# Per-column scales turned in 32x32 blocks by VectorE and placed by DMA instead of TensorE transposes, in an attention and FFN kernel on one core

## The chip, the cores and the metric

The kernel runs on one core of one Trainium2 chip. The metric is the time of one execution on the device in microseconds (us). TensorE is called PE in the profile, VectorE is DVE, ScalarE is ACT, GpSimd is POOL and SyncE, which only issues DMAs here, is SP.

## What is computed

The input x has 8 sequences of 512 rows and 128 columns, all in fp32. Four layers follow one another, each with a residual: attention a (16 heads of 8, attention *between the heads of one row*), an FFN, attention b (a linear attention over buckets of 64 rows), and the same FFN again.

```python
# a: scores between heads of the same row
scores = einsum('bshd,bstd->bsht', Q, K) / sqrt(8); out = einsum('bsht,bstd->bshd', softmax(scores), V)
# b: q softmaxed over its 8 values, k = exp(k), sums over buckets that came before
attn = einsum('bhnsd,bhnde,bhns->bhnse', q, context, 1 / max(den, 1e-6))
# ffn: 8 heads of 64, full softmax attention over the 512 rows, output weighted by a gate
s = sigmoid(x @ Ws); scores = zeros_like(s) with the top 3 of 8 of s kept
attn = softmax(q k^T / 8); out = attn @ v
proj = out @ Wo[h] + bo[h]; y = sum over h of proj * scores[..., h]
x = x + a(layernorm(x)); x = x + ffn(layernorm(x)); x = x + b(layernorm(x)); x = x + ffn(layernorm(x))
```

## The kernel before

Every sequence goes through the FFN twice, so there are 16 FFN jobs, one per *period*. A period works through 32 *units* (8 heads by 4 row tiles of 128). The places 0 to 31 of a period name the unit beside which other work is put; a job that began in one period goes on in the next, so its places run from 0 to 63 (place 40 is place 8 of the following period). Beside periods 0 to 6 runs layer a of a later sequence, beside periods 6 to 14 layer b. The five engines have one instruction stream each, and the order in every stream is written out by hand through these places.

**A unit.** TensorE makes the scores of unit u+2 in two fp32r passes (an fp32r operand keeps fewer bits, so a value is split into a high and a low part; L1418, L1419), VectorE takes the negated row maximum (`max_step`, L1008), ScalarE the exponential with the row sum (`exp_step`, L764), TensorE turns the 128x512 block by four transposes (`turn_step`, L1426), and ScalarE copies it from PSUM to `probs_t` (`move_step`, L770). Three score banks and two banks for turned blocks let the engines run some two units apart.

**A pair of heads.** `pv_step` (L1441) multiplies all of `probs_t` by v into the bank `heads_out`. The result has channels on partitions and rows along the free dimension, so each of its columns has to be multiplied by gate / row sum of that row. That scale lies with rows on partitions: VectorE takes the reciprocal (`recip_step`, L1013), GpSimd multiplies by the gate and spreads it over 128 columns (`scale_w`, L624), TensorE turns it by four transposes into the bank `misc` (L1396), ScalarE copies it to `scale_t` (L733), and VectorE multiplies (`out_step`, L1019). The names "3-", "0", "1", "2" in the tables of places are the pairs; "-" means the previous job, "+" the next.

**The rest of an FFN job.** q, k and v come through `misc` in three fp32r passes each (`split_product`, L1369 to L1371); ScalarE copies the high part and VectorE subtracts it for the low part (`lower_parts`, L975). SP places q and k where the scores need them by 8 DMAs a pair (`place_rows`). The gate's logits are four tiles of three fp32r passes of 8 columns. `gate_step` (L982 to L991) is in two parts, between which GpSimd marks ties (`gate_marks`). The gate is turned by four transposes (L1392). `wo_step` sums the output projection in the bank `side`: per tile an fp32 matmul of gate and bias (L1452) and four of the heads (L1454). TensorE's fp32 matmul shows as two records of the profile, a transpose or an fp32r pass as one.

**Layer a** puts its products, 2048 elements a partition per tile, on GpSimd (L483 for scores, L490 for values), in two buffers. VectorE sums them in halves (`a_scores_sum` L1060, `a_values_sum` L1094), takes a maximum and subtracts it (`a_softmax`, L1073 and L1074), sums, and normalises (L1107). **Layer b** makes q, k and v in fp32 (`side_qkv`, L1477), sums contexts (`b_sums`) and masks them on GpSimd (`b_mask_step`). The middle periods of both kinds run in hardware loops (`Fori`), the others are straight code.

## Time and profile before

| | us |
|---|---|
| median of 3 runs | 1212.51 |
| lowest, highest | 1211.49, 1212.54 |
| the profiled execution | 1212.49 |
| its span, first to last instruction | 1210.7 |
| mean granted clock of TensorE | 0.976 of 2.4 GHz |

The page gives busy time by engine, the chain of waits that ended last, and groups of instructions by line. Durations of neighbouring matmuls overlap, since they are pipelined; what one holds the engine for is read from start to start. A first-half period (layer a beside the FFN) and a second-half period (layer b beside it) are read apart, because different engines set their length.

### The profile page before, as it was taken

The page shows a single profiled execution, that of the slowest core. Times are in us where ns is not written, and L with a number is a line of the kernel's source. Part 1 is how long each engine was busy: PE and PEld are TensorE (multiplying, and loading weights), DVE is VectorE, ACT ScalarE, POOL GpSimd, SP SyncE. Part 2 cuts the span into 40 slices and gives each one's busy share as a digit, 9 for nine tenths or more (in the row PEclk, how much of TensorE's full clock was granted, in tenths as well). Part 3 has the DMA queues.
Part 4 walks back from the last instruction along what each step waited for, and adds up shares of the span by engine and source line. Part 5 has one row for each costly group of instructions (what it writes and reads, how often), then busy time and mean ns, then how long its engine had stood idle before and what let it go on. Part 6 is the DMA issues. An engine that isn't in the chain of part 4 may idle for free.

```text
span 1210.7 us, 21089 instructions
## 1 busy us (share of the span) xinstructions
PE 1112.8 (92%) x6568; PEld 783.7 (65%) x6568; DVE 856.8 (71%) x1663; ACT 848.5 (70%) x2002; POOL 445.4 (37%) x280
## 2 busy tenths in 40 slices
PE   3258999898999989899999999999999999999998
PEld 1145567575766757566776777677677767767675
DVE  7898886969779696986656666665666657565543
ACT  4056776767678677767868786886868688686774
POOL 7754955838386593840212112021211202121100
PEclk8579999999999999999999999999999999999999
DMA  4013232233233133233323332332343233234340
GB/s 122 0 44 82 49 88 69 62 87 80 57 80 84 46 87 87 52 79 87 74 58 87 87 72 58 95 82 56 87 95 81 51 93 87 54 85 96 88 96 10
DMA packets 56597, 88.85 MB, mean 73 GB/s; under 512 B 8552, under 2 KB 15216, under 8 KB 56560
## 3 DMA queue, kind: packets, MB, share of 16 engines
q1 hardware_dynamic: 56560, 88.38, 31.0%
q8 instruction: 20, 0.33, 0.1%
q14 instruction: 17, 0.14, 0.0%
...
## 4 chain that ended last, share of the span: by engine, by line
PE 70%; DVE 18%; issue 5%; ACT 4%; POOL 1%; DVEq 0%; DMA 0%; ACTq 0%; POOLq 0%
PE heads_out L1441 15%; PE turned L1426 14%; PE scores L1418 8%; PE scores L1419 7%; PE side L1454 4%; DVE neg_max L1008 4%; DVE a_s L1060 4%; PE misc L1369 3%; PE misc L1371 3%; PE misc L1370 3%; PE side L1477 3%; DVE s_o L1094 3%; ACT probs L764 2%; PE misc L1396 1%; PE side L1465 1%
## 5 line engine op out<-in xcount | busy, mean ns | idle before, releaser
L1008 DVE TENSOR_REDUCE neg_max<-scores 128x1 f32<-128x512 f32 x512 | 343.8, 680 | 139.3 <-PE scores L1419 139.2
L764 ACT ACTIVATE probs<-scores,neg_max 128x512 f32<-128x512 f32 x512 | 356.4, 696 | 69.5 <-DVE neg_max L1008 68.1
L770 ACT ACTIVATE probs_t<-turned 128x512 f32<-128x512 f32 x512 | 308.3, 602 | 93.3 <-PE turned L1426 90.9
L1426 PE MATMUL turned<-ident,probs 128*128 128x128 f32 x2048 | 312.6, 275 | 23.6 <-ACT probs L764 22.3
L1426 PEld LDWEIGHTS turned<-ident,probs 128*128 128x128 f32 x2048 | 247.9, 141 | 93.7 <-ACT probs L764 45.9
L624 POOL TENSOR_TENSOR scale_w<-gate,recip 128x512 f32<-128x512 f32 x63 | 65.9, 1046 | 543.5 <-DVE recip L1013 426.4
L1418 PE MATMUL scores<-k_lo,q_rows 128*128 128x512 f32 x512 | 259.1, 506 | 6.0 <-DVE k_lo L975 5.1
L1441 PE MATMUL heads_out<-probs_t,v_sb 128*64 128x512 f32 x1008 | 230.2, 598 | 0.0
L1419 PE MATMUL scores<-k_twice,q_rows 128*128 128x512 f32 x512 | 203.5, 398 | 0.0
L1441 PEld LDWEIGHTS heads_out<-probs_t,v_sb 128*64 128x64 f32 x1008 | 66.8, 136 | 117.8 <-issue 116.0
L1418 PEld LDWEIGHTS scores<-k_lo,q_rows 128*128 128x128 f32 x512 | 97.8, 191 | 68.5 <-issue 55.4
L490 POOL TENSOR_TENSOR a_prod<-a_p,s_qkv 128x2048 f32<-128x2048 f32 x27 | 125.7, 4671 | 15.8 <-DVE s_o L1094 14.6
L483 POOL TENSOR_TENSOR a_prod<-s_qkv 128x2048 f32<-128x2048 f32 x26 | 121.2, 4671 | 27.5 <-DVE a_s L1060 16.7
L764 ACT ACTIVATION_READ_ACCUMULATOR probs<-scores,neg_max 128x1 f32 x512 | 108.1, 211 | 0.0
L1419 PEld LDWEIGHTS scores<-k_twice,q_rows 128*128 128x128 f32 x512 | 98.7, 193 | 7.9
L1019 DVE TENSOR_TENSOR out_t<-heads_out,scale_t 128x512 f32<-128x512 f32 x63 | 43.0, 683 | 60.4 <-PE heads_out L1441 60.4
L1094 DVE TENSOR_REDUCE s_o<-a_prod 128x64 f32<-128x1024 f32 (+1 forms) x55 | 73.5, 1336 | 0.0
L1060 DVE TENSOR_REDUCE a_s<-a_prod 128x128 f32<-128x1024 f32 (+1 forms) x54 | 71.6, 1326 | 0.0
L738 ACT ACTIVATE q_hi<-misc 128x512 fp32r<-128x512 f32 x63 | 37.6, 596 | 40.0 <-PE misc L1371 40.0
L733 ACT ACTIVATE scale_t<-misc 128x512 f32<-128x512 f32 x64 | 37.9, 592 | 39.5 <-PE misc L1396 39.5
L975 DVE TENSOR_TENSOR q_lo<-misc,q_hi 128x512 fp32r<-128x512 f32 x63 | 43.4, 689 | 29.5 <-ACT q_hi L738 28.6
L1454 PE MATMUL side<-wo,out_t 128*128 128x128 f32 x480 | 63.4, 275 | 0.0
...
## 6 DMA issues: line engine op xcount, KB each, us to landing
q_rows<-q_hi SPq DMA_DIRECT2D x126, 256.0 KB, 3.7
...
q_rows<-q_lo SPq DMA_DIRECT2D x126, 128.0 KB, 3.7
out_dram<-x_all SPq DMA_DIRECT2D x7, 256.0 KB, 2.5
x_all<-in_L_attn_a_x_dram SPq DMA_DIRECT2D x2, 256.0 KB, 3.2
...
probs_t<-in_L_ffn_Wq_dram SPq DMA_DIRECT2D x1, 256.0 KB
wo<-in_L_ffn_Wo_dram SPq DMA_DIRECT2D x1, 256.0 KB
```

What stands on the lines that cost most here:

```text
L483: return engine.tensor_tensor(dst.rearrange("p (h t d) -> p h t d", h=AH, t=AH), q.to_broadcast([P, AH, AH, AD]), k.to_broadcast([P, AH, A ...
L490: return engine.tensor_tensor(dst.rearrange("p (h d t) -> p h d t", h=AH, d=AD), w.to_broadcast([P, AH, AD, AH]), v.to_broadcast([P, AH, A ...
L764: nc.scalar.activation(probs[:, u % 4, :], scores[u % 3][:, :], ACT.Exp, bias=neg_max[:, u:u + 1], accum_out=row_sum[:, u:u + 1]).then_inc ...
L770: nc.scalar.activation(probs_t[:, h % 4, :, t * P:(t + 1) * P], turned[u % 2][:, :].rearrange("p (c q) -> p c q", c=NT), ACT.Copy)\
L1008: nc.vector.tensor_reduce(neg_max[:, u:u + 1], scores[u % 3][:, :], AX.X, ALU.max, negate=True)\
L1060: ins = nc.vector.reduce_sum(a_s[:, t * AH:(t + 1) * AH, :][:, heads, :], src.rearrange("p (h t d) -> p h t d", h=AH, t=AH)[:, heads, :, : ...
L1094: ins = nc.vector.reduce_sum(s_o[:, t, :].rearrange("p (h d) -> p h d", h=AH)[:, heads, :], src.rearrange("p (h d t) -> p h d t", h=AH, d= ...
L1418: nc.tensor.matmul(dst, q_rows[:, p % 2, a, 1, q], k_lo[:, p % 2, :], start=True, stop=False)
L1419: nc.tensor.matmul(dst, q_rows[:, p % 2, a, 0, q], k_twice[:, p % 2, a, :], start=False, stop=True).then_inc(scores_ready, 1)
L1426: last = nc.tensor.transpose(tile_of(turned[u % 2], c), probs[:, u % 4, c * P:(c + 1) * P], ident[:, :])
L1441: last = nc.tensor.matmul(heads_out[a * FD:(a + 1) * FD, :], v_sb[:, c, h * FD:(h + 1) * FD], probs_t[:, h % 4, c, :], start=(c == 0), sto ...
L1454: last = nc.tensor.matmul(tile_of(side, t), out_t[:, p, t * P:(t + 1) * P], wo[:, p, :], start=False, stop=(p == NP - 1))
```

## The change

- The scales no longer go through TensorE. `scale_step` on VectorE multiplies reciprocals and gate (8 values a partition) into a 128x128 tile that is otherwise zero and turns it in 32x32 blocks. SP writes the two rows of each of four groups of partitions to DRAM (`scale_out`, two DMAs), waits for them, and reads them back spread over 64 partitions each (`scale_in`). GpSimd's product and ScalarE's copy are gone. Only the very last pair still takes the old way.
- The gate is put three times side by side (high, low, high part), turned in blocks by VectorE and placed by four DMAs (`place_gate`). The bias is split likewise into rows of `bo_rows`, and gate by bias is one fp32r matmul per tile instead of one in fp32.
- The logits take two fp32r passes instead of three: the weights' high and low parts stand side by side (16 columns), and the two exponentials are multiplied afterwards.
- Layer b's q, k and v take three fp32r passes instead of one fp32 matmul; VectorE makes the low part of the turned x (place 16), and the weights are split once by GpSimd.
- Of layer a, GpSimd takes the subtraction of the maximum (`a_subtract`), the normalisation (`a_normalise`), and an addition that halves the product of the last value tile before VectorE sums it.
- All `Fori` loops become straight code, periods 0 to 6 and 7 to 15 get tables of their own, and most places are new. `x_all` has 8 slots instead of 16.

```diff
--- before.py
+++ after.py
...
-        MISC_SLOTS = {0: "q1", 2: "k1", 4: "scale3-", 5: "v0", 6: "v1", 7: "v2", 8: "v3", 9: "q2", 11: "k2", 13: "scale0", 15: "q3", 17: "k3", 18: "gate_t", 19: "scale1", 20: "xt+", 23: "logits+", 24: "q0+", 26: "k0+", 28: "scale2"}
-        PV_SLOTS = {3: ("3-", (0, 1, 2, 3)), 13: ("0", (0, 1, 2, 3)), 19: ("1", (0, 1, 2, 3)), 26: ("2", (0, 1, 2, 3))}
-        RECIP_SLOTS = {0: "3-", 7: "0", 17: "1", 22: "2"}
-        OUT_SLOTS = {6: "3-", 17: "0", 19: "1", 30: "2"}
-        WO_SLOTS = {13: (0,), 14: (1, 2), 15: (3,)}
-        WO_ADD = 15
-        GATE_SLOTS = (3, 9)
-        NORM_SLOT, XN_SLOT = (13, 16)
...
-        A_NORM, A_XN, A_XT, A_QKV = 13, 13, 16, (17, 18, 21, 23)
-        A_SCORES = (21, 22, 23, 24, 25, 26, 27, 28)
-        A_VALUES = (30, 31, 33, 35, 36, 37, 38, 39)
-        A_SOFTMAX, A_EXP, A_SUMS, A_RECIP = (24, 29), (26, 29), (31, 34), 36
-        A_NORMALISE, A_OT, A_FC, A_ADD = 40, 41, 43, 43
...
+        FIRST_PLACES = Places(
+            misc={0: "q1", 2: "k1", 4: "v0", 6: "v1", 7: "v2", 8: "v3", 9: "q2", 11: "k2", 15: "q3", 17: "k3", 20: "xt+", 23: "logits+", 24: "q0+", 26: "k0+"},
+            pv={1: "3-", 13: "0", 21: "1", 26: "2"}, scale={0: "3-", 11: "0", 15: "1", 24: "2"}, out={7: "3-", 18: "0", 21: "1", 29: "2"},
+            wo={14: (0, 1, 2), 15: (3,)}, wo_add=15, gate=(1, 8), marks=5,
+            place_gate=16, norm=13, rstd=15, xn=16, store=24)
+        SECOND_PLACES = Places(
+            misc={0: "q1", 2: "k1", 4: "v0", 6: "v1", 7: "v2", 8: "v3", 9: "q2", 12: "k2", 15: "q3", 17: "k3", 20: "xt+", 22: "logits+", 24: "q0+", 26: "k0+"},
+            pv={3: "3-", 13: "0", 19: "1", 27: "2"}, scale={2: "3-", 12: "0", 20: "1", 23: "2"}, out={7: "3-", 16: "0", 23: "1", 29: "2"},
+            wo={12: (0,), 14: (1,), 15: (2, 3)}, wo_add=15, gate=(2, 8), marks=9,
+            place_gate=15, norm=14, rstd=16, xn=18, store=17)
...
+        A_NORM, A_XN, A_XT, A_QKV = 13, 14, 16, (17, 19, 21, 22)
+        A_SCORES = (20, 20, 22, 23, 25, 26, 26, 28)
+        A_VALUES = (30, 31, 33, 33, 35, 38, 38, 38)
+        A_MAX, A_EXP, A_SUMS, A_RECIP = (24, 29), (26, 30), (35, 36), 36
+        A_OT, A_FC, A_ADD = 42, 43, 43
...
+        B_NORM, B_XN, B_XT, B_XT_LO, B_QKV = 13, 14, 16, 16, (18, 20, 22, 24)
         B_MAX, B_EXP, B_SOFTMAX, B_QT = 25, 25, 25, 29
-        B_CTX, B_SUM, B_ATT, B_OUT = (31, 32, 36), (31, 34, 35), (37, 39), (38, 39)
+        B_CTX, B_SUM, B_ATT, B_OUT = (31, 33, 36), (31, 35, 38), (38, 39), (38, 39)
         B_OT, B_FC, B_ADD = 41, 43, 43
...
-        G_REST_VALUES = (32, 36, 36, 39)
-        G_MASKS = (34, 34, 35, 37, 39, 39, 39)
+        REST_SCORES, REST_SOFTMAX, REST_EXP = {2: 33, 3: 34}, {1: 34}, {0: 34, 1: 35}
+        REST_VALUES, REST_SUMS, REST_RECIP, REST_NORMALISE = (35, 38, 41, 42), (37, 38), 38, 42
+        REST_OT, REST_FC, REST_ADD = 42, 44, 43
...
+        G_SPLIT = 15
+        G_SIDE_RSTD, G_SCORES, G_VALUES = 9, (17, 21, 21, 21), (26, 32, 32, 32)
+        G_SUBTRACT, G_NORMALISE = (21, 27), 38
+        G_REST_VALUES = (34, 34, 37, 38)
+        G_MASKS = (37, 37, 37, 37, 37, 37, 37)
+        TREE_SCORES, TREE_VALUES = (), (3,)
...
+            def scale_out(n, p):
+                k = n * NP + p
+                sp.wait_ge(scale_turned_ready, k + 1)
+                if k >= 2:
+                    sp.wait_ge(scale_t_ready[p % 2], 16 * (k // 2))
+                for a in range(2):
+                    sp.dma_start(scale_rows[p % 2, a].rearrange("(i c) -> i c", i=QUADRANTS),
+                                 scale_turned[a:P:QUADRANT, p % 2, :]).then_inc(scale_rows_ready, 16)
+            def scale_in(n, p):
+                k = n * NP + p
+                sp.wait_ge(scale_rows_ready, 32 * (k + 1))
+                if k >= 2:
+                    sp.wait_ge(heads_scaled, k - 1)
+                src = scale_rows[p % 2]
+                sp.dma_start(scale_t[:, p % 2, :], bass.AP(src.tensor, src.offset, [[T, 2], [0, FD], [1, T]]))\
+                    .then_inc(scale_t_ready[p % 2], 16)
+            def place_gate(n):
+                sp.wait_ge(gate_turned_ready, n + 1)
+                sp.wait_ge(f_x_done, n)
+                for i in range(QUADRANTS):
+                    sp.dma_start(gate_t[0:3 * FH, :].bitcast(fp32)
+                                 .rearrange("p (t i q) -> p t i q", t=NT, i=QUADRANTS)[:, :, i, :],
+                                 gate_turned[i * QUADRANT:i * QUADRANT + 3 * FH, :]
+                                 .rearrange("p (t q) -> p t q", t=NT)).then_inc(gate_t_ready, 16)
...
+            def period(p):
+                for u in range(UNITS):
+                    if u - 1 in p.at.scale and runs(p.phase, p.at.scale[u - 1]):
+                        s, pair = seq_of(p.n, p.at.scale[u - 1])
+                        scale_out(s, int(pair))
...
                     .then_inc(s_rstd_ready, 1)
...
-                pool.wait_ge(gate_ready, n + 1)
-                nc.gpsimd.tensor_tensor(
-                    scale_w[:, :, :, :],
-                    gate[:, :, 2 * p:2 * p + 2].rearrange("p t (a o) -> p t a o", o=1).to_broadcast([P, NT, 2, FD]),
-                    recip[:, :, :].rearrange("p a (t o) -> p t a o", o=1).to_broadcast([P, NT, 2, FD]),
-                    ALU.mult).then_inc(scale_ready, 1)
...
+                v = summed_view(prod_of(m, kind, t), kind)
+                n = v.shape[-1] // 2
+                nc.gpsimd.tensor_tensor(v[:, :, :, 0:n], v[:, :, :, 0:n], v[:, :, :, n:2 * n], ALU.add)\
+                    .then_inc(a_prod_ready, 1)
...
+            def a_subtract(m, g):
+                pool.wait_ge(a_max_ready, (m - A_AHEAD) * 2 + g + 1)
+                rows = slice(g * 2 * AH, (g + 1) * 2 * AH)
+                nc.gpsimd.tensor_tensor(a_s[:, rows, :], a_s[:, rows, :],
+                                        a_max[:, rows].rearrange("p (h o) -> p h o", o=1)
+                                        .to_broadcast([P, 2 * AH, AH]), ALU.subtract).then_inc(a_s_ready, 1)
+            def a_normalise(m):
+                pool.wait_ge(a_prod_used, pool_products(m) + (2 * NT + 2))
+                pool.wait_ge(a_rec_ready, m + 1)
+                o = s_o[:, :, :].rearrange("p t (h d) -> p (t h) d", d=AD)
+                nc.gpsimd.tensor_tensor(o, o, a_rec[:, :].rearrange("p (h o) -> p h o", o=1)
+                                        .to_broadcast([P, NT * AH, AD]), ALU.mult).then_inc(s_o_ready, 1)
...
@@ -688,10 +839,10 @@
             a_scores_step(1, 2)
             a_scores_step(1, 3)
             period(first_period())
-            with pool.Fori(0, A_LOOP) as k:
+            for k in range(0, A_LOOP):
                 period(a_period(k))
...
-                    links.link(nc.vector.tensor_scalar(g_den[:, :, :], g_exp[:, :, :], 1.0, None, ALU.add))
+                    links.link(nc.vector.tensor_tensor(g_den[:, :, :], g_exp[:, :, 0, :], g_exp[:, :, 1, :], ALU.mult))
+                    links.link(nc.vector.tensor_scalar(g_den[:, :, :], g_den[:, :, :], 1.0, None, ALU.add))
                     links.link(nc.vector.reciprocal(g_sig[:, :, :], g_den[:, :, :]))
...
+                    ins = nc.vector.scalar_tensor_tensor(out=gate[:, :, :], in0=g_rank[:, :, :], scalar=TOPK - 0.5,
+                                                         in1=g_sig[:, :, :], op0=ALU.is_lt, op1=ALU.mult)
+                    ins.then_inc(gate_ready, 1)
+                    dve.wait_ge(gate_ready, n + 1)
+                    links.link(nc.vector.tensor_copy(gate_parts[:, :, 0:3:2, :], gate[:, :, :].rearrange(
+                        "p t (o h) -> p t o h", o=1).to_broadcast([P, NT, 2, FH])))
+                    links.link(nc.vector.tensor_tensor(gate_parts[:, :, 1, :], gate[:, :, :],
+                                                       gate_parts[:, :, 0, :].bitcast(fp32), ALU.subtract))
+                    if n:
+                        dve.wait_ge(gate_t_ready, QUADRANTS * 16 * n)
+                    ins = nc.vector.transpose(gate_turned[:, :], gate_parts[:, :, :, :].rearrange(
+                        "p t k h -> p (t k h)").bitcast(fp32))
+                    ins.then_inc(gate_turned_ready, 1)
...
-            def recip_step(n, p):
+            def scale_step(n, p):
+                k = n * NP + p
                 dve.wait_ge(exp_done, n * UNITS + PAIR * (p + 1))
+                dve.wait_ge(gate_ready, n + 1)
+                if k:
+                    dve.wait_ge(scale_turned_ready, k)
+                else:
+                    dve.wait_ge(scale_cleared, 2)
                 nc.vector.reciprocal(recip[:, :, :], row_sum[:, PAIR * p:PAIR * (p + 1)]
                                      .rearrange("p (a t) -> p a t", a=2)).then_inc(recip_ready, 1)
+                dve.wait_ge(recip_ready, k + 1)
+                nc.vector.tensor_tensor(scale[:, :, 0:2], gate[:, :, 2 * p:2 * p + 2],
+                                        recip[:, :, :].rearrange("p a t -> p t a"), ALU.mult).then_inc(scale_ready, 1)
+                dve.wait_ge(scale_ready, k + 1)
+                if k >= 2:
+                    dve.wait_ge(scale_rows_ready, 32 * (k - 1))
+                nc.vector.transpose(scale_turned[:, p % 2, :], scale[:, :, :].rearrange("p t c -> p (t c)")).then_inc(scale_turned_ready, 1)
             def out_step(n, p):
                 dve.wait_ge(heads_ready, n * NP + (p + 1))
-                dve.wait_ge(scale_t_ready, n * NP + (p + 1))
-                nc.vector.tensor_tensor(out_t[:, p, :], heads_out[:, :], scale_t[:, :], ALU.mult)\
+                dve.wait_ge(scale_t_ready[p % 2], 16 * ((n * NP + p) // 2 + 1))
+                nc.vector.tensor_tensor(out_t[:, p, :].rearrange("p (t i q) -> p t i q", t=NT, i=QUADRANTS),
+                                        heads_out[:, :].rearrange("p (t i q) -> p t i q", t=NT, i=QUADRANTS),
+                                        scale_t[:, p % 2, :].rearrange("p (i t q) -> p t i q", t=NT, i=QUADRANTS),
...
+                if m >= A_AHEAD:
+                    nc.vector.reduce_max(top[:, rows], a_s[:, rows, :], AX.X).then_inc(a_max_ready, 1)
+                    return
...
+                    if e == B_XT_LO:
+                        dve.wait_ge(b_xt_hi_ready, m + 1)
+                        nc.vector.tensor_tensor(b_xt_lo[:, :], side[:, :], b_xt_hi[:, :].bitcast(fp32), ALU.subtract)\
+                            .then_inc(b_xt_lo_ready, 1)
                     if e == B_MAX:
...
-                        last = split_product(misc[:, t * FH:(t + 1) * FH], tile_of(xt_hi, t), tile_of(xt_lo, t),
-                                             ws_hi[:, :], ws_lo[:, :])
-                if name == "gate_t":
-                    pe.wait_ge(gate_ready, s + 1)
-                    for t in range(NT):
-                        last = nc.tensor.transpose(misc[0:FH, t * P:(t + 1) * P], gate[:, t, :], ident[:, :])
-                if name[:5] == "scale":
-                    pe.wait_ge(scale_ready, s * NP + (int(name[5]) + 1))
-                    for t in range(NT):
-                        last = nc.tensor.transpose(tile_of(misc, t),
-                                                   scale_w[:, t, :, :].rearrange("p a d -> p (a d)"), ident[:, :])
+                        dst = misc[:, 2 * t * FH:2 * (t + 1) * FH]
+                        nc.tensor.matmul(dst, tile_of(xt_hi, t), ws_both[:, :, :].rearrange("p k h -> p (k h)"),
+                                         start=True, stop=False)
+                        last = nc.tensor.matmul(dst[:, 0:FH], tile_of(xt_lo, t), ws_both[:, 0, :],
+                                                start=False, stop=True)
...
+                        pe.wait_ge(bo_placed, 3 * 16)
                     pe.wait_ge(heads_scaled, n * NP)
-                nc.tensor.matmul(tile_of(side, t), gate_t[:, t * P:(t + 1) * P], bo[:, :], start=True, stop=False)
...
+                if layer == "b":
+                    if t == 0:
+                        pe.wait_ge(b_xt_lo_ready, m + 1)
+                        if m == 0:
+                            pe.wait_ge(b_w_split, 1)
+                    split_product(side[:, 0:3 * C], tile_of(b_xt_hi, t), tile_of(b_xt_lo, t), b_w_hi[:, :], b_w_lo[:, :])\
+                        .then_inc(side_full, 1)
+                    return
...
```

## Rows read from the trace of the kernel before

**Rows 1.** The page: busy time, share and instructions of each engine.
```profile
PE 1112.8 (92%) x6568; PEld 783.7 (65%) x6568; DVE 856.8 (71%) x1663; ACT 848.5 (70%) x2002; POOL 445.4 (37%) x280
```

**Rows 2.** Busy time by stretch: stretch, us, then each engine, PEclk, DMA share, GB/s.
```profile
322.25:394.07 71.82, 67.29 (x396) 46.46 (x394) 59.63 (x108) 52.08 (x124) 45.54 (x18) 1.00 0.31 73
...
818.14:888.38 70.24, 69.81 (x428) 50.07 (x426) 44.42 (x102) 52.93 (x126) 11.52 (x17) 1.00 0.33 78
...
1028.80:1099.00 70.20, 69.78 (x428) 50.06 (x426) 44.28 (x101) 52.93 (x126) 11.52 (x16) 1.00 0.34 79
```

**Rows 3.** TensorE's timeline, a second-half period: start, us (these overlap), what.
```profile
892.55 0.39 PE L1452 MATMUL side<-bo,gate_t 128*128 128x128 f32 x2
892.77 1.06 PE L1454 MATMUL side<-wo,out_t 128*128 128x128 f32 x8
...
900.70 0.81 PE L1477 MATMUL side<-b_w,s_xt 128*128 128x384 f32 x2
...
901.58 0.40 PE L1419 MATMUL scores<-k_twice,q_rows 128*128 128x512 f32 x1
...
903.90 0.60 PE L1396 MATMUL misc<-ident,scale_w 128*128 128x128 f32 x4
904.34 0.60 PE L1426 MATMUL turned<-ident,probs 128*128 128x128 f32 x4
904.87 3.65 PE L1441 MATMUL heads_out<-probs_t,v_sb 128*64 128x512 f32 x16
...
911.91 0.60 PE L1426 MATMUL turned<-ident,probs 128*128 128x128 f32 x4
...
912.58 0.40 PE L1419 MATMUL scores<-k_twice,q_rows 128*128 128x512 f32 x1
912.82 0.17 PE L1369 MATMUL misc<-ws_lo,xt_hi 128*128 128x8 f32 x1
...
914.07 0.66 PE L1426 MATMUL turned<-ident,probs 128*128 128x128 f32 x4
```

**Rows 4.** Chain of waits in order of time, a first-half period: start, us, what.
```profile
350.05 0.25 PE misc L1371
...
385.05 0.50 PE misc L1369
```

**Rows 5.** VectorE's timeline, the same period and the next one's start.
```profile
353.63 0.92 DVE L1074 TENSOR_TENSOR a_s<-a_s,a_max 128x512 f32<-128x512 f32 x1
...
365.15 1.21 DVE L1094 TENSOR_REDUCE s_o<-a_prod 128x64 f32<-128x1024 f32 x1
366.27 0.68 DVE L1008 TENSOR_REDUCE neg_max<-scores 128x1 f32<-128x512 f32 x1
366.87 0.67 DVE L1082 TENSOR_REDUCE a_sum<-a_p 128x32 f32<-128x512 f32 x1
...
373.96 0.58 DVE L982 TENSOR_SCALAR g_den<-g_exp 128x32 f32<-128x32 f32 x1
...
387.81 0.19 DVE L991 SCALAR_TENSOR_TENSOR gate<-g_rank,g_sig 128x32 f32<-128x32 f32 x1
...
392.44 0.86 DVE L931 BATCH_NORM_STATS2 f_stats<-x_all 128x6 f32 x4
```

**Rows 6.** GpSimd's timeline in the same period.
```profile
368.94 1.04 POOL L624 TENSOR_TENSOR scale_w<-gate,recip 128x512 f32<-128x512 f32 x1 [0.45 <-DVE recip L1013]
369.94 4.57 POOL L490 TENSOR_TENSOR a_prod<-a_p,s_qkv 128x2048 f32<-128x2048 f32 x1
```

**Rows 7.** Line 982 in the whole span: shortest, median, longest in ns.
```profile
L982 DVE TENSOR_SCALAR g_den<-g_exp x16: 170/172/3021, 77.2 to 1143.9; 128x32 f32<-128x32 f32 x16
```

**Rows 8.** The page: DMA queue, and one kind of DMA (us to landing).
```profile
q1 hardware_dynamic: 56560, 88.38, 31.0%
...
out_dram<-x_all SPq DMA_DIRECT2D x7, 256.0 KB, 2.5
```

**Rows 9.** SP's timeline: issue of DMAs.
```profile
335.38 0.59 SPq L531 DMA_DIRECT2D k_twice<-k_hi  x1
```

390 lines of the change are left out of this document (237 added, 153 removed).

## Prediction

> **What bounds the kernel now.** I read the page's busy line first: TensorE is busy 92% of the span, VectorE 71%, ScalarE 70% [rows 1]. The average hides two stages, so the second view was the busy time period by period [rows 2]. A period of the second half (layer b beside the FFN) lasts 70.24 us and TensorE is busy for 69.81 of them; a period of the first half (layer a beside it) lasts 71.82 with TensorE at 67.29, VectorE at 59.63 and GpSimd at 45.54. The second half is TensorE's; whatever leaves its stream there leaves the time. The third view was the chain of waits inside a first-half period: after a matmul group that ends at 350.3 it runs through VectorE until TensorE takes it back at 385.05 [rows 4], some 35 us, in places 24 to 31 and 0 to 9. The rest is TensorE's. The granted clock is 1.00 (2.4 GHz) in every steady period [rows 2], so no clock is to be won back.
>
> **What leaves TensorE.** Start-to-start differences in TensorE's timeline are the prices [rows 3]. Four transposes of 128x128: 904.34 - 903.90 = 0.44 us. A period has four such groups for the scales and one for the gate; all five go: 2.2 us. Logits: twelve small matmuls from 912.82 to 914.07, 0.104 each; four go: 0.4. Bias: 892.77 - 892.55 = 0.22 for the two records that one fp32 matmul makes; in fp32r it is one record, as the 512-column fp32r matmuls are. One record cannot cost under zero nor, here, over 0.22; I take 0.11, half: four tiles save 0.44 (bounds 0 to 0.9). Together **3.05 us a period**. Layer b's q/k/v: an fp32 matmul with 384 columns holds TensorE for 901.58 - 900.70 less the scores matmul between them (fp32r, 512 columns: 912.82 - 912.58 = 0.24), 0.64; three fp32r passes of 384/512 of 0.24 are 0.54; four tiles save 0.4 (bounds -0.3, if each pass has the price of a 512-column one, to 0.4). So a b period sheds **3.45 us**. A plain slot there costs 912.82 - 911.91 = 0.91, so this is nearly four slots of work.
>
> The Trainium skill (VectorE: DVE Perf Modes, "The three transpose paths") says VectorE's transpose stays within 32x32 blocks and is not a full 128x128 one; that is why the change has to place its blocks by DMA, and no row here prices that instruction. Its figure of 311 ns (bf16, 128x128) would leave my sum as it stands.
>
> **What ScalarE sheds** is four copies of 512 elements a period and one for the gate; it is at 52.93 of 70.24 in a b period [rows 2] and binds nowhere for long, so I count nothing.
>
> **What VectorE gains.** Per pair of heads a product of 8 elements and a 128-element transpose. Small operations take 0.19 to 0.2 us, a 128-element statistic 0.86/4 = 0.22, a 512-element operation 366.87 - 366.27 = 0.60 [rows 5]. The transpose lies between 0.1 and 0.6; I take 0.25 by the 128-element row. With two links of a few hundredths the step costs 0.55 more than the reciprocal it had (bounds 0.3 to 0.9), 2.2 a period. The gate gains a product, a copy, a subtraction and a transpose: 1.2 (0.8 to 2). Layer b's lower part x_lo is one 512-element operation, 0.6. In b periods this is about 4 us on an engine with 26 us free [rows 2]: hidden. In a periods VectorE loses the two subtractions (0.9 each), the normalisation (0.60), and half of the last value tile's two reductions (366.27 - 365.15 = 1.12 each, to 0.6): 3.4, against 3.4 gained. So it is a draw in sum; what counts is where.
>
> **The VectorE stretch of an a period.** Before, places 24 to 9: 30 operations of 0.60 (18 maxima, 5 lower parts, 2 outputs, 2 sums, 2 maxima of a, 1 normalisation) 18.0; 13 half-tile reductions of 1.12, 14.6; two subtractions 1.8; gate 2.3; reciprocals 0.8: 37.5 us, against the 35 of the chain. After, one score reduction moves to place 20, another to 20, and pair 1's heads stand at place 21, so VectorE catches up under 3.6 us of TensorE work and the stretch runs from place 22 to 9: 31 x 0.60 = 18.6; 12 x 1.12 = 13.4; two halved reductions 1.2; two scale steps 1.3; gate 3.6; reciprocal 0.5: 38.6. The other twelve places are TensorE's: before, 71.8 - 37.5 = 34.3 for fourteen; less places 22 and 23 (two slots 1.8, q/k/v 0.65, logits 1.25), less two scale groups, gate and bias (1.75): 28.8. Sum 67.4; I add 0.6 for the hand-overs: **68.0, 3.8 less than before**.
>
> **GpSimd** sheds four scale products of 1.04 and gains two subtractions and a normalisation of the same 512 elements and one addition of half a product (4.57 / 2) [rows 6]: 4.2 against 5.4 on 45.5 of 68: it does not bind. Its order matters below.
>
> **SP's queue.** Each pair adds three DMAs, each gate four. An issue costs up to 0.6 us [rows 9], so some 8 us a period more on a queue that issues 32 of them now. In SP's order `scale_out` stands ahead of the next q or k, `scale_in` behind it; a k placed late would hold the scores. Cover for a scale: from place 20 to 23, the tightest (pair 1, second half), TensorE still has the heads (3.6 [rows 3]) and three slots with the turned x, two q/k/v tiles and logits, 8.6 us; the chain is two issues 1.1, a landing 2.5 (an output of 256 KB takes that [rows 8]), an issue 0.5, a landing 2.5: 6.6. Hidden. If the cover is gone, VectorE waits at `out_step`, and the maxima behind it wait too. Loops turned into straight code I count at zero: the stretch that leads out of the loop into code that is straight already (1028.80 to 1099.00) takes the same 70.20 us as those inside it [rows 2].
>
> **The sum**, against the profiled execution (span 1210.7, time 1212.5, the median of the runs): seven b periods x 3.45 = 24.2; the period after them and the last, without b's q/k/v, 3.05 each = 6.1; five a periods x 3.8 = 19; the period of the turn 4.2; the first period, half bound by VectorE, 1; the start pays two memsets and one copy, -0.5. That is 54.0. I give back 1.5 for new waits where TensorE has less to hide latency with: 52.5. **1160 us.** With everything else as forecast the unknown prices (bias, b's passes, transposes) move this by -12 to +21 (bias 0.44 x 16 either way; q/k/v up to 0.7 x 7 dearer; in six a periods two scale steps and the gate 0.9 us cheaper to 1.5 dearer).
>
> **Rivals.**
> (1) *A port wait takes the a half's gain.* `g_den`, a one-source TENSOR_SCALAR in SBUF, takes 0.17 in the median and 3.02 once; in the a period shown it takes 0.58 and ends at 374.54, where GpSimd's product (369.94 + 4.57 = 374.51) ends [rows 5 to 7]. So it waits for a running GpSimd operation. The Trainium skill (GPSIMD Engine Reference, "Key points") says that GpSimd shares its SBUF interfaces with VectorE's two-port modes; the trace agrees, with these numbers. The change moves the gate's first part from place 3 to place 1. Counted from a's second maximum at place 29, GpSimd has 0.7 + 0.1, a subtraction 1.05, a product 4.6: it starts the next product at 6.45; VectorE reaches `g_den` at about 6.75. By these sums it misses the gap by 0.3 us, which is less than their error, and would wait up to 4.3. Then six a periods gain nothing: **1185**.
> (2) *The a half does better:* if VectorE's stretch shrinks to TensorE's work, an a period falls to 66 and less: **1146**.
> (3) *Slower: the way through DRAM.* `scale_in` reads two rows and writes 128 partitions. If it runs on two DMA engines instead of sixteen, each moves 64 packets; a packet takes 31.0% x 16 x 1210.7 / 56560 = 0.106 us [rows 8], so 6.8 us beside the 2.5: a landing of 9.3. Past a landing of 4.5 us the tightest place stalls; at 9.3 it stalls 4.8 us in each of 8 periods (38), k placed behind it comes 2 to 3 us late (20), and the first half loses about 3 us in 6 periods beside its gain (18): 1160 + 76 = **1236**. Slower than before from a landing of about 8 us. For it: nothing in the trace has such a shape. Against: DMA engines are a third busy. The Trainium skill (DMA: Bandwidth & Descriptors, "Why a DMA increments its semaphore by 16 and not by 1") says a DMA is split over the largest number up to 16 that divides the slowest dimension of both sides, which is two here; no run so far shows it.
> (4) *The change doesn't do what it says:* fp32r records that save nothing on bias and q/k/v: 1168, inside the range.
>
> **How the numbers follow.** Forecast with its unknown prices 0.50, port wait 0.25, better 0.10, DRAM way in full 0.07, in part (1190 to 1215) 0.05, anything else 0.03. The range 1144 to 1190 takes the first three. 0.2% is about what a measurement of this kernel can tell from no change. Faster 0.91, same 0.01, slower 0.08.
>
> **What would show it.** No `misc<-ident,scale_w` groups but one; 384-column fp32r passes near 0.18 apart; bias records near 0.11; b periods of 66.8, a periods of 68. Right on the a half if `g_den` stays near 0.2, wrong if near 4. `scale_t` landings under 4.5 us and no wait of `out_step` on a DMA; if the b periods are not shorter by 3 us, the step on TensorE's stream is wrong.

## The result, and the profile after

| | before | after |
|---|---|---|
| median, us | 1212.33 (4 runs) | 1302.49 (4 runs) |
| lowest, highest | 1211.49, 1212.54 | 1301.24, 1305.20 |
| span of the profiled execution | 1210.7 | 1299.5 |
| mean granted clock, of 2.4 GHz | 0.976 | 0.936 |

The ratio is 1.0748, 95% interval 1.0729 to 1.0767: 90 us slower, where 52 less were forecast. One execution of e5 below (1213.81 us) was in a slower state of the program and is left out of its median. The page of the kernel after (busy time, the DMA queue, the chain that ended last, two groups of instructions and one kind of DMA), against [rows 1] and [rows 8]:

```profile
PE 1114.0 (86%) x6156; PEld 772.5 (59%) x6156; DVE 914.0 (70%) x1845; ACT 814.8 (63%) x1925; POOL 408.0 (31%) x243
...
q1 hardware_dynamic: 72718, 105.96, 32.7%
...
HBM read 20.19 MB, written 2.36 MB: 17 GB/s over the span
...
PE 25%; DMA 23%; DVE 19%; SPq 17%; ACT 8%; issue 5%; POOL 2%; DVEq 0%; POOLq 0%
...
L1603 PE MATMUL scores<-k_lo,q_rows 128*128 128x512 f32 x512 | 256.7, 501 | 20.5 <-DMA k_twice<-k_hi 15.4
...
L1198 DVE TENSOR_TENSOR out_t<-heads_out,scale_t 128x512 f32<-128x512 f32 x63 | 43.4, 689 | 119.3 <-DMA scale_t<-scale_rows 119.3
```

TensorE has 412 instructions fewer and is 88 us further from filling the span. The chain now runs through DMAs and SP's issues for 40% of its length, and `out_step` waited 119.3 us on one kind of DMA. The queue is not full: 32.7% against 31.0% [rows 8]. Of the 20.19 MB read from DRAM, 16.5 are this load: 63 times 256 KB.

The same by period, from one start of `f_rstd` to the next (us; the median where there are several). "Mended" is the last experiment, e11. `f_rstd` moved from place 12 to 15 (16 in the second half), so the first period gains and the last loses some units by the cut; their sum can be compared:

| | before | after | two loads (e1) | e4 | e7 | e10 | mended (e11) |
|---|---|---|---|---|---|---|---|
| first + last | 172.07 | 187.58 | 173.26 | 173.79 | 172.01 | 174.83 | 166.36 |
| second | 69.46 | 75.54 | 68.80 | 67.64 | 65.55 | 64.84 | 65.83 |
| a, five | 71.82 | 80.53 | 73.21 | 72.42 | 69.70 | 69.64 | 69.45 |
| the turn | 69.92 | 81.02 | 70.18 | 70.03 | 70.06 | 73.26 | 69.93 |
| b, seven | 70.21 | 71.60 | 66.17 | 66.17 | 66.16 | 69.61 | 66.16 |

Two periods of the kernel after by stretch, as [rows 2]:

```profile
358.19:438.02 79.83, 68.17 (x366) 45.34 (x365) 63.17 (x117) 49.68 (x118) 45.75 (x19) 0.96 0.32 80
822.41:893.33 70.92, 67.16 (x404) 47.57 (x403) 47.69 (x115) 50.80 (x120) 7.45 (x13) 1.00 0.38 94
```

In the b period TensorE has 67.16 us of busy time against 69.81 before: its work left, and 3.8 us of idleness came. The chain of waits of this b period, in order of time, says where from:

```profile
826.98 0.90 SPq L622
827.92 0.84 SPq L622
828.79 0.78 SPq L622
829.62 0.78 SPq L622
830.44 0.54 SPq L594
...
834.25 1.58 DMA scale_rows<-scale_turned
835.84 6.98 DMA scale_t<-scale_rows
...
849.33 0.48 SPq L594
849.85 0.60 SPq L595
850.49 0.60 SPq L594
851.13 4.89 DMA k_twice<-k_hi
...
867.05 1.69 DMA scale_rows<-scale_turned
868.75 7.70 DMA scale_t<-scale_rows
```

`scale_t` lands 7.0 to 7.7 us after its issue here (on the chains of the whole execution 7.0 to 8.0 us, once 9.5), a k that is issued after it takes 4.89, and the gate's four DMAs (L622) hold SP for 3.4 us with k (L594, L595) behind them. Two rows of VectorE and one of GpSimd from an a period of the same trace show a second cost:

```profile
405.36 2.06 DVE L1188 TENSOR_TENSOR scale<-gate,recip 128x8 f32<-128x8 f32 x1
...
409.46 2.45 DVE L1136 TENSOR_TENSOR g_den<-g_exp 128x32 f32<-128x32 f32 x1
...
402.86 9.00 POOL L551 TENSOR_TENSOR a_prod<-a_p,s_qkv 128x2048 f32<-128x2048 f32 x2
```

Both small operations take 0.17 to 0.18 us elsewhere. The first ends at 407.42, when the first of GpSimd's two products of 4.5 us ends (407.4), the second at 411.91, when the other does (411.86).

### The profile page after: what moved, and what is told of

The parts are those of the page before. It is cut to its first block, busy times and chain, and to the rows that moved or that the text cites. A ratio compares the mean times of both kernels' runs of the same rounds, so it can differ in the third digit from the quotient of the medians.

```text
span 1299.5 us, 17912 instructions
## 1 busy us (share of the span) xinstructions
PE 1114.0 (86%) x6156; PEld 772.5 (59%) x6156; DVE 914.0 (70%) x1845; ACT 814.8 (63%) x1925; POOL 408.0 (31%) x243
## 3 DMA queue, kind: packets, MB, share of 16 engines
q1 hardware_dynamic: 72718, 105.96, 32.7%
HBM read 20.19 MB, written 2.36 MB: 17 GB/s over the span
## 4 chain that ended last, share of the span: by engine, by line
PE 25%; DMA 23%; DVE 19%; SPq 17%; ACT 8%; issue 5%; POOL 2%; DVEq 0%; POOLq 0%
DMA scale_t<-scale_rows 18%; PE heads_out L1626 5%; DVE neg_max L1173 4%; PE turned L1611 4%; SPq L622 4%; SPq L595 3%; DVE s_o L1279 3%; SPq L594 3%; DMA k_twice<-k_hi 3%; ACT probs L911 3%; PE scores L1603 3%; SPq L587 3%; PE scores L1604 3%; PE side L1641 2%; DMA scale_rows<-scale_turned 2%
## 5 line engine op out<-in xcount | busy, mean ns | idle before, releaser
L1611 PE MATMUL turned<-ident,probs 128*128 128x128 f32 x2048 | 328.1, 285 | 43.0 <-ACT probs L911 41.1
L1611 PEld LDWEIGHTS turned<-ident,probs 128*128 128x128 f32 x2048 | 259.4, 146 | 133.3 <-ACT probs L911 75.3
L1626 PE MATMUL heads_out<-probs_t,v_sb 128*64 128x512 f32 x1008 | 235.0, 609 | 0.0
L1604 PE MATMUL scores<-k_twice,q_rows 128*128 128x512 f32 x512 | 210.1, 410 | 0.0
L1603 PEld LDWEIGHTS scores<-k_lo,q_rows 128*128 128x128 f32 x512 | 102.1, 199 | 79.7 <-issue 71.6
L792 POOL TENSOR_TENSOR b_ctx<-a_prod,ctx_mask 128x144 f32<-128x144 f32 x56 | 26.2, 492 | 388.1 <-DVE a_prod L1332 301.0
L1198 DVE TENSOR_TENSOR out_t<-heads_out,scale_t 128x512 f32<-128x512 f32 x63 | 43.4, 689 | 119.3 <-DMA scale_t<-scale_rows 119.3
L1604 PEld LDWEIGHTS scores<-k_twice,q_rows 128*128 128x128 f32 x512 | 102.6, 200 | 2.9
L1560 PE MATMUL misc<-xt_lo,w_hi 128*128 128x512 f32 x126 | 56.4, 447 | 34.7 <-ACT g_exp L879 24.1
L1242 DVE TENSOR_REDUCE a_s<-a_prod 128x128 f32<-128x1024 f32 (+1 forms) x54 | 70.8, 1329 | 4.6 <-POOL a_prod L544 4.5
L736 POOL TENSOR_TENSOR s_rstd<-s_var,minus_half 128x4 f32<-128x4 f32 x14 | 14.3, 1019 | 179.0 <-DVE s_var L1092 179.0
L1279 DVE TENSOR_REDUCE s_o<-a_prod 128x64 f32<-128x1024 f32 (+2 forms) x55 | 66.0, 1228 | 1.1 <-POOL a_prod L551 1.1
```

The costliest lines, as they stand in the source:

```text
L1242: ins = nc.vector.reduce_sum(a_s[:, t * AH:(t + 1) * AH, :][:, heads, :], src[:, heads, :, 0:upto], AX.X)
L1279: ins = nc.vector.reduce_sum(s_o[:, t, :].rearrange("p (h d) -> p h d", h=AH)[:, heads, :], src[:, heads, :, 0:upto], AX.X)
L1603: nc.tensor.matmul(dst, q_rows[:, p % 2, a, 1, q], k_lo[:, p % 2, :], start=True, stop=False)
L1604: nc.tensor.matmul(dst, q_rows[:, p % 2, a, 0, q], k_twice[:, p % 2, a, :], start=False, stop=True).then_inc(scores_ready, 1)
L1611: last = nc.tensor.transpose(tile_of(turned[u % 2], c), probs[:, u % 4, c * P:(c + 1) * P], ident[:, :])
L1626: last = nc.tensor.matmul(heads_out[a * FD:(a + 1) * FD, :], v_sb[:, c, h * FD:(h + 1) * FD], probs_t[:, h % 4, c, :], start=(c == 0), sto ...
```

## The experiments

Theory A: the load of `scale_t` is slow because it runs on two DMA engines. Theory E: VectorE's small operations wait for GpSimd. The rivals are that the way through DRAM costs this whatever its shape, that SP's order does it, and that VectorE's waits are covered. All kernels but e9 start from the kernel after: e3 has the edits of e12 in it, e4 and e5 the loads of e1, e7, e8 and e11 also the reductions of e4, e10 and e11 the places of e7 too, and e10 has no load of the scale at all. e3 and e9 leave part of layer a out, as their expectations say.

### e1: two loads

```diff
-sp.dma_start(scale_t[:, p % 2, :], bass.AP(src.tensor, src.offset, [[T, 2], [0, FD], [1, T]]))
+for a, own in enumerate((LOW, HIGH)):
+    sp.dma_start(scale_t[own, p % 2, :], bass.AP(src.tensor, src.offset + a * T, [[0, FD], [1, T]]))
```

> The changed kernel with scale_in as two DMAs, one per head of the pair, each over 64 partitions (slowest dimension 64 on both sides), instead of one DMA whose slowest dimension is 2. Theory A (the one DMA ran on two engines, 64 packets of 2 KB each, one after the other): scale_t's landing falls from 7.0 to 7.7 us to 2.5 to 3.5, out_step's wait on it from 119.3 us in all to under 25, and the time from 1302 to 1195 to 1225; the rest of the gap to the forecast of 1160 has other causes. Rival B (the cost is the reading of the same two 2 KB rows of DRAM 64 times, or the way through DRAM itself, whatever the number of engines): landings stay at 6.5 or more and the time within 1% of 1302. Rival C (the chain of write, wait, read is too long even so, with landings at 3): wait falls by half at most, 1250 or more.

Measured: 1195.02 us (1189.88 to 1199.74), ratio 0.9846 (0.9805 to 0.9887) to the kernel before. The page of e1 has the landing (us, at the end), and the stretches follow:

```profile
scale_t<-scale_rows SPq DMA_DIRECT2D x126, 128.0 KB, 2.9
```

```profile
482.16:561.69 79.53, 68.41 (x366) 46.23 (x365) 67.75 (x116) 49.54 (x118) 45.86 (x18) 0.91 0.33 81
963.58:1029.73 66.15, 66.11 (x404) 47.79 (x403) 47.92 (x115) 50.38 (x120) 7.45 (x12) 1.00 0.41 101
```

The same bytes from the same two DRAM rows land in 2.9 us (2.8 to 4.3), `out_step` waits 16.1 us for them in place of 119.3, 107 us are gone and b periods are full of TensorE again. Rivals B and C fall. One a period in five is 79.5, which A doesn't explain.

### e6: two loads by columns

```diff
+for c in range(2):
+    sp.dma_start(scale_t[:, p % 2, c * (T // 2):(c + 1) * (T // 2)],
+                 bass.AP(src.tensor, src.offset + c * (T // 2), [[T, 2], [0, FD], [1, T // 2]]))
```

> The changed kernel with scale_in as two DMAs again, but each over both heads and half of the columns: the slowest dimension is still 2, a packet is 1 KB. Theory A (what counts is the slowest dimension: each such DMA goes to two engines): if both go to the same two engines, 2 x 64 packets of 1 KB are the same bytes, landing 5 to 7.5 us, time 1270 to 1310. If the second goes to two other engines, 3.5 to 4 us and 1205 to 1230. Rival G (the gain of the two loads came from having two DMAs under way, not from the dimension): landing near 3, time within 0.5% of 1195.

Measured: 1359.67 us, ratio 1.1215 (1.1198 to 1.1232), slower than the single load. From e6's chain of waits:

```profile
903.76 0.54 SPq L615
904.34 7.91 DMA scale_t<-scale_rows
```

Two DMAs with a slowest dimension of 2 take 7.8 us and more, also where they move half the columns each; two with a slowest dimension of 64 take 2.9. So it is not the number of DMAs (rival G falls). e1 has the pieces of the kernel after (2 KB) and only divides them otherwise; e6 has twice as many of half the size, so its 7.9 can hold something of that too. That the loads with a slowest dimension of 2 run on two engines is the reading that fits; no view shows the engines one by one. The time missed the range upwards by 50: landings up to 10.0 and another issue in every pair.

### e2 and e12: the gate's DMAs later

```diff
-place_gate=16, norm=13, ...    # first half
+place_gate=18, norm=13, ...
-place_gate=15, norm=14, ...    # second half
+place_gate=18, norm=14, ...
```

> The changed kernel with place_gate at place 18 in every period (it was 16 and 15), so that pair 3's k and the scale ahead of it are issued before the four gate DMAs and not behind them. Theory D (in the a periods four issues of 0.85 us each, 3.4 us, stand ahead of k3 and the scale, and the chain of waits runs through them): 10 to 25 us faster than the changed kernel, 1278 to 1292. Rival (these issues fall into time in which SP has to wait for VectorE anyway): within 0.3%, 1299 to 1306.

> Both edits, two loads of the scale and the gate's DMAs at place 18. If the two causes are separate, their gains add up: 1180 to 1205, which is faster than the kernel before (1212) by 0.6 to 2.7%. If one hides the other, the time is that of the better one within 3 us. b periods then near 67.5, a periods near 72.

Measured: e2 1287.03 us (ratio 1.0615, 1.0597 to 1.0633), 15 less than the kernel after, as theory D has it. e12, with e1's loads as well, 1200.68 (1193.12 to 1206.78), ratio 0.9885 (0.984 to 0.9929): no better than e1, and the gains do not add up. The order of SP costs only while the load behind it is slow. e12 also shows what makes an a period of 79. VectorE's and GpSimd's timeline:

```profile
431.71 5.87 DVE L1189 TENSOR_TENSOR scale<-gate,recip 128x8 f32<-128x8 f32 x1
...
419.50 18.06 POOL L544 TENSOR_TENSOR a_prod<-s_qkv 128x2048 f32<-128x2048 f32 x4 [9.85 <-ACT s_qkv L934]
```

The scale of pair 2 comes while GpSimd makes four products in a row, and is held until the last ends (437.58 and 437.56), past the end of the third at 433.0. Two periods earlier in the same execution it started as long before the end of the third product, and went on there, while the fourth ran:

```profile
285.77 1.42 DVE L1189 TENSOR_TENSOR scale<-gate,recip 128x8 f32<-128x8 f32 x1
...
287.11 4.56 POOL L544 TENSOR_TENSOR a_prod<-s_qkv 128x2048 f32<-128x2048 f32 x1
```

The profiled execution of e1 has one such long wait (4.64 us, in the period of 79.5), that of e12 two. This fits the scatter of e1 and e12 by 10 and 14 us; the other executions have no trace.

### e3 and e9: half of each value product

```diff
-w.to_broadcast([P, AH, AD, AH]), v.to_broadcast([P, AH, AD, AH])
+w.to_broadcast([P, AH, AD // 2, AH]), v[..., 0:AD // 2, :].to_broadcast([P, AH, AD // 2, AH])
```

> As the run with both edits, but GpSimd makes only half of each value product of layer a from the third sequence on (2.3 us instead of 4.5 each, 20 products less by 2.3 us; that half of layer a's weighted values is left out, the tile keeps what stood there). Theory E (VectorE operations with two inputs in SBUF, the scale product and g_den, wait until GpSimd's running operation ends, some 4 us per a period on VectorE's stretch): L1188 and L1136 fall from means of 0.35 and 1.0 us to 0.2 and 0.5, and the five looped a periods and the turn are 2 to 4 us shorter each, 12 to 24 us in all. Rival F (those waits are covered, a's length is VectorE's own work and the hand-overs): under 5 us in all.

> A control on the kernel before: as in e3, GpSimd makes only half of each value product of layer a from the third sequence on (half of layer a's weighted values is left out). Theory E (what e3 saved was VectorE's waits for GpSimd inside its own operations): the kernel before had one such wait of 0.4 us a period, so it gains little, a periods 71 to 71.8, time 1207 to 1212. Rival F (a's length goes with the length of the products themselves, since the value sums wait for them): about the 4.8 us a period of e3, six periods, 1183 to 1190.

Measured: e3 1177.94 us, 23 less than e12, a periods 68.45; e9, the same edit on the kernel before, 1218.47, ratio 1.0052 (1.0036 to 1.0067), so slightly slower. Half the product gives 4.8 us a period (from the 73.3 of e12's shorter ones) where VectorE has its small operations beside it, and nothing where it hasn't. E holds and F falls, though e9 came out 6 us above its range. The same wait in another place accounts for that much: VectorE's subtraction of 512 elements took 0.84 us in the median before, and 12 of them now take 0.5 us more each. e9's group:

```profile
L1081 DVE TENSOR_TENSOR a_s<-a_s,a_max 128x512 f32<-128x512 f32 x12 | 16.3, 1355 | 0.4
```

### e4: the small products by reduction

```diff
-nc.vector.tensor_tensor(scale[:, :, 0:2], gate[:, :, 2 * p:2 * p + 2], recip[...], ALU.mult)
+nc.vector.tensor_reduce(scale[:, :, 0:2], both[:, :, 2 * p:2 * p + 2, :], AX.X, ALU.mult)
-nc.vector.tensor_tensor(g_den[:, :, :], g_exp[:, :, 0, :], g_exp[:, :, 1, :], ALU.mult)
+nc.vector.tensor_reduce(g_den[:, :, :], g_exp[...].rearrange("p t k h -> p t h k"), AX.X, ALU.mult)
```

> The two loads again, and the two small products on VectorE that waited for GpSimd (scale from gate and reciprocal; g_den from the two exponentials) written as a TENSOR_REDUCE with a multiplication over two values that lie side by side, instead of a TENSOR_TENSOR with two sources. TENSOR_REDUCE and RECIPROCAL showed no long case beside GpSimd's products so far. Theory E (a TENSOR_TENSOR with both sources in SBUF waits until the running GpSimd operation ends, a reduction doesn't): the longest of both lines stays under 0.4 us, the a periods fall from 73.2 (and now and then 79) to 68 to 70, the six of them and the time by 20 to 35: 1160 to 1175. Rival F (every VectorE operation on SBUF waits there, or the next one in line does it in place of these: g_den's addition of 1, then g_gt): the wait of 2.1 and 2.5 us only moves to the next line and the time stays within 0.5% of 1195.

Measured: 1188.19 us (1186.69 to 1188.96), ratio 0.98 (0.9786 to 0.9813). That is 7 us less than e1, where 20 to 35 were expected. e4's timelines:

```profile
447.87 0.20 DVE L1138 TENSOR_REDUCE g_den<-g_exp 128x32 f32<-128x64 f32 x1
448.11 4.22 DVE L1139 TENSOR_SCALAR g_den<-g_den 128x32 f32<-128x32 f32 x1
...
443.17 9.12 POOL L552 TENSOR_TENSOR a_prod<-a_p,s_qkv 128x2048 f32<-128x2048 f32 x2
```

No reduction waited (63 scales of 169 to 173 ns), and its trace has no period of 79. But VectorE, 2 us earlier now, has the addition of 1 ready at 448.11, 0.4 us after the end of GpSimd's first product (443.17 + 4.56), and it waits for the second. This is the missed gap of rival (1), 0.3 and 4.3 us there, 0.4 and 4.2 here.

### e5: GpSimd's products in halves

```diff
+for g in range(2):   # heads 0 to 7, then 8 to 15: 1024 elements each
+    nc.gpsimd.tensor_tensor(summed_view(prod_of(m, kind, t), kind)[:, heads, :, :], ...)
```

> The two loads, TENSOR_TENSORs as they are, and each 2048-element product of GpSimd from the third sequence on as two instructions of 1024 elements. Theory E in its narrow form (VectorE waits for the one GpSimd instruction that runs, and comes in between two): no wait of the scale or g_den line over 2.5 us, mean about half of before (scale 0.35 us, g_den up to 2.5), a periods 1 to 3 us shorter, 1180 to 1192, and none of the periods of 79. Rival (it waits until GpSimd's queue is idle): waits as long as with whole products, time 1190 to 1200 or, with a fixed cost per GpSimd instruction, more.

Measured: 1194.26 us (1192.92 to 1198.72), ratio 0.9846 (0.9828 to 0.9864): nothing won. Waits beside value products are no longer than a half (2.25, 2.31), but two follow each other. Beside score products five waits ended with the half that ran (0.80 to 1.44 us), and one was otherwise; VectorE's, GpSimd's rows and the stretches (PE, PEld, DVE, ACT, POOL, clock) around it:

```profile
212.76 5.33 DVE L1209 TENSOR_TENSOR scale<-gate,recip 128x8 f32<-128x8 f32 x1
...
199.48 18.58 POOL L765 TENSOR_TENSOR a_prod<-s_qkv 128x1024 f32<-128x1024 f32 x8 [9.85 <-ACT s_qkv L954]
...
206.00:212.00 6.00, 5.97 (x33) 4.00 (x30) 4.69 (x7) 3.90 (x10) 6.00 (x4) 1.00 0.13 45
212.00:218.00 6.00, 2.04 (x14) 1.40 (x11) 5.97 (x3) 1.38 (x4) 6.00 (x3) 1.00 0.36 87
218.00:224.00 6.00, 4.33 (x15) 2.42 (x17) 5.96 (x10) 4.32 (x10) 1.12 (x2) 0.72 0.30 70
```

Eight instructions of 2.3 us ran in a row. The operation came during the sixth, got in neither behind it nor behind the seventh, and waited to the last one's end (218.09 and 218.06). So the narrow form of E does not hold every time, and neither does its rival, that GpSimd's queue must be idle. The last column but two is the clock: after 6 us with TensorE busy for 2.04 it was granted 0.72 in the next 6, partly the 1.2 GHz level. The five long waits beside score products (4.64 to 5.87 us; one each in e1, e3 and e5, two in e12) make their periods 5.4 to 6.8 us longer than the others of the same execution.

### e7 and e8: the gate at place 7

```diff
-gate=(1, 8), marks=5     # first half, on top of e4
+gate=(7, 10), marks=8    # e7
+gate=(7, 9), marks=7     # e8
```

> As e4 (two loads, products by reduction), and in the a half the gate's first part at place 7, its marks at 8 and its second part at 10 (they were 1, 5 and 8). In e4 the addition of 1 in g_den came 0.4 us after the end of GpSimd's first value product of a period (448.11 against 447.73) and waited 4.22 us for the end of the next. By place 7 GpSimd's products of the period are made. Theory E: the wait is gone and not moved, g_den's lines stay near 0.2 us in the steady a periods, these fall from 72.1 to 73.3 to 68 to 70, and the time to 1160 to 1175, near the forecast of 1160. Rival: the wait was covered by VectorE's wait for value sums behind it, or the marks on GpSimd now come late for the scale of pair 0: 1183 or more.

> As e7, but marks at 7 and the second part at 9. With the marks ahead of the normalisation's neighbours on GpSimd, the second part has one unit less to wait: if VectorE waits for the marks there, 3 to 10 us slower than e7; if the marks are in time, within 2 us of e7.

Measured: e7 1170.85 us (1168.17 to 1171.36), ratio 0.9659 (0.9646 to 0.9672); e8 1178.78, 0.9724 (0.9709 to 0.9738). e7's wait is gone and did not move; an a period of it, with the clock back at 1.00:

```profile
393.89:463.65 69.76, 64.85 (x366) 43.63 (x365) 59.27 (x117) 49.57 (x118) 45.91 (x18) 1.00 0.38 92
```

The two together, e4 and e7, are 24 us. e8 is 8 us slower than e7 though its second gate step never waited for the marks (0.0 us idle before `g_rank`), so neither case of the expectation holds. The traces show another: in e8 these six small operations stand directly ahead of a maximum, ScalarE waits for it 1.05 us before it copies `s_ot`, and TensorE waits for the copy. e8's row and e7's:

```profile
464.13 1.13 PE L1685 MATMUL side<-a_fc,s_ot 128*128 128x128 f32 x8 [1.84 <-ACT s_ot L939]
...
456.32 1.13 PE L1685 MATMUL side<-a_fc,s_ot 128*128 128x128 f32 x8 [0.69 <-ACT s_ot L939]
```

These 1.15 us are what the a periods differ by (70.8 against 69.7 in the median).

### e10: the scales by TensorE again

```diff
-scale_out(s, int(pair)); scale_in(s, int(pair)); nc.vector.transpose(scale_turned[...], scale[...])
+nc.scalar.activation(scale_w[:, pr % 2, :, :, :], scale[...].to_broadcast([P, NT, 2, FD]), ACT.Copy)
+nc.tensor.transpose(tile_of(misc, t), scale_w[:, pr % 2, t, :, :].rearrange("p a d -> p (a d)"), ident[:, :])
+nc.scalar.activation(scale_t[:, pr % 2, :], misc[:, :], ACT.Copy)
```

> As e7, but the scales go through TensorE again as in the kernel before: VectorE makes the 8 products a partition by reduction, ScalarE spreads them over 128 columns and copies the turned block to scale_t, TensorE turns four blocks per pair; scale_out, scale_in and the transposes on VectorE are gone. All other parts of the change stay. Theory H (what a b period won came mostly from the scale groups): 16 transposes of 0.11 us, 1.75 us a period, come back: b periods from 66.15 to 67.9, a periods within 1 us of e7 (less VectorE work, more TensorE), time 1171 + 9 x 1.75 = 1187, range 1180 to 1195. Rival: the way through DRAM, even on all engines, costs as much in waits (17.5 us of out_step on scale_t in e7) as it saves on TensorE: within 4 us of 1171. If it is faster than e7, moving the scales was a loss at its best.

Measured: 1199.44 us (1198.53 to 1200.03), ratio 0.9891 (0.9876 to 0.9907), so 29 us more than e7, 12 more than the 1187 expected and 4 above its range. b periods are 69.61 and not 67.9. A b period by stretch, and the row that has the rest, from TensorE's timeline:

```profile
884.85:954.46 69.61, 68.69 (x420) 49.13 (x419) 46.78 (x111) 54.49 (x128) 7.46 (x12) 1.00 0.35 81
...
907.27 0.66 PE L1593 MATMUL misc<-ident,scale_w 128*128 128x128 f32 x4 [0.62 <-DVE q_lo L1144]
```

Start to start the four groups take 1.84 us of a period, but each must also find the bank `misc` free: here it waits 0.62 us for VectorE to be done with q, and over the period the passes ahead of such waits hold TensorE for 1.3 us more than in e7. a periods are the same as in e7 (69.64). So moving the scales is worth 3.45 us a b period once its load is fast, nearly twice the 1.84 of the transposes, and the other parts of the change are worth only 0.60 there (70.21 to 69.61), where 1.69 was forecast for them.

### e11: the places of the first period's leftover as before

```diff
-REST_VALUES, REST_SUMS, REST_RECIP = (35, 38, 41, 42), (37, 38), 38
+REST_VALUES, REST_SUMS, REST_RECIP = (38, 39, 40, 41), (36, 40), 40
-G_REST_VALUES = (34, 34, 37, 38)
+G_REST_VALUES = (32, 36, 36, 39)
```

> As e7, with the places of the first period's leftover of layer a (REST_ tables, values on GpSimd) as in the kernel before. From unit 0's maximum to the next period's, the first period took 78.6 us before and 82.3 in e7. Theory I (the new REST places do it): 78.5 to 80, time 2 to 4 us less, 1167 to 1169. Rival J (it is the gate and scale work added on VectorE there, with TensorE at its lower clock for most of that period): within 1 us of e7, or slower.

Measured: 1163.78 us (1163.51 to 1166.78), ratio 0.9608 (0.9595 to 0.9621), 7 less than e7, where 2 to 4 were expected. The first period, from unit 0's maximum to the next one's, is 78.7 (82.3 in e7, 78.6 before). Theory I holds for 4 us of it. The last period is 1.8 shorter too, where nothing was changed; why is open. The page's chain of e11, to be read against the one of the kernel after:

```profile
PE 62%; DVE 12%; POOL 8%; SPq 8%; issue 4%; ACT 3%; DMA 3%; DVEq 0%; POOLq 0%
```

## Why the prediction was wrong

**The step that failed** is the last of the part on SP's queue: "a landing 2.5: 6.6. Hidden." The row behind it was of an output that leaves from 128 partitions [rows 8]; the load has a slowest dimension of 2. Its other terms were near: issues 0.60 each, `scale_rows` landed in 1.6 to 1.7 (2.5 taken), then 7.0 to 7.7 where 2.5 stood, which makes the chain 10 to 11 us against a cover of 8.6. e1 puts 107 us on it. With this, the port waits (e4, e7) and the first period's places (e11) mended, the time is within 4 us of the 1160 forecast. Part of that is luck: against the kernel before, e11's seven b periods gained 28 us (24 forecast), its five a periods 12 (19), and the period of the turn nothing (4.2).

**Rival (3)** was this case, with 0.07 in full and 0.05 in part. Its mechanism is borne out by e1 and e6 together; its landing of 9.3 was longer than all but one on the chains, and its price of 76 us too low. It set the point from which it decides at a landing of 8, and 7.0 to 7.7 already made the kernel 7% slower. It let one place in a b period stall, and 3 us in an a period; against e1 the b periods lost 5.4 and the a periods 7.3 in the median. The cover was counted in TensorE's work up to `out_step`, yet `out_step` stands in VectorE's stream, which comes there sooner, with the maxima behind it (that part is argued). The Trainium skill (DMA: Bandwidth & Descriptors, "Why a DMA increments its semaphore by 16 and not by 1") has the number of engines as the largest up to 16 that divides the slowest dimension of both sides, so 2 for the load and 16 for e1's. The landings agree, 7.0 to 7.7 against 2.9 us; the number of engines itself is in no trace. A rule known, a shape that nothing in the trace had, and a loss of this size deserved more than that.

**TensorE's stream** was right in its sum and mixed in its terms. A b period sheds 4.05, with 3.45 forecast. Start to start: scales and gate 2.17 (2.2 taken); logits 1.25 to 0.81, 0.44 (0.4). The bias saves 0.07 a tile and not 0.11:

```profile
822.92 0.31 PE L1639 MATMUL side<-bo_rows,gate_t 128*128 128x128 f32 x1
823.07 1.11 PE L1641 MATMUL side<-wo,out_t 128*128 128x128 f32 x8
```

823.07 - 822.92 = 0.15, against 0.22 [rows 3]. b's q/k/v went from 0.64 to 0.60 a tile, 0.16 a period where 0.4 was taken. The rest, some 1.0, was not forecast, and half of it stands in the rows around the fp32 matmuls. A tile of b's q/k/v before, and one of e7:

```profile
900.27 0.60 PE L1426 MATMUL turned<-ident,probs 128*128 128x128 f32 x4
900.70 0.81 PE L1477 MATMUL side<-b_w,s_xt 128*128 128x384 f32 x2
901.06 0.69 PE L1418 MATMUL scores<-k_lo,q_rows 128*128 128x512 f32 x1
...
947.11 0.60 PE L1614 MATMUL turned<-ident,probs 128*128 128x128 f32 x4
947.47 0.42 PE L1563 MATMUL side<-b_w_lo,b_xt_hi 128*128 128x384 f32 x1
...
948.08 0.40 PE L1606 MATMUL scores<-k_lo,q_rows 128*128 128x512 f32 x1
948.31 0.40 PE L1607 MATMUL scores<-k_twice,q_rows 128*128 128x512 f32 x1
```

The four transposes ahead hold TensorE for 900.70 - 900.27 = 0.43 us before and 0.36 in e7; over a period the transposes of all units go from 13.7 to 13.2. Another 0.3 is a wait for ScalarE, behind the transposes of `a_s`, that e7 does not have. The first score pass behind q/k/v goes from 901.58 - 901.06 = 0.52 to 0.23, and with it the 32 first score passes of a period from 11.1 to 9.9; that is no further gain, as the 0.64 and 0.60 hold it already. By e10 the split between the terms was wrong as well: 3.45 for the scales (1.76 forecast) and 0.60 for all the rest.

**VectorE** pays 0.31 for a transpose (0.25 taken, 0.1 to 0.6 allowed). The a periods were forecast at 68.0: e3 has 68.45, e11 69.45. The draw in sum was right (VectorE is busy for 59.27 us of e7's a period and was for 59.63 before). The waits below are most of what was missing; the last 1.5 us stays open.

**Rival (1)** happened beside rival (3). It had 25 us for g_den alone; e4 and e7 took out 24, but from two places: VectorE's new product for the scale waits as well (2.06), which the forecast did not name. The gap that g_den would miss by 0.3 us was missed by 0.4 in e4. GpSimd's order "matters below", said the forecast, and looked only at the gate.

**The clock** was called settled. It was, for a full TensorE; with waits in them the a periods shown ran at 0.91 to 0.98, and the long waits cost about as much as they lasted or more. **The first period** was to gain 1 and lost 4, by its new places (e11); **the last** was to shed 3.05 and shed 0.8 (from unit 0's maximum on 74.0 before, 73.3 in e7). **Straight code** at zero cost was not tested by itself; b periods of 66.16, below the 66.8 forecast, leave little room for a cost.
